# Moving the threshold sums, the mask check, the mask transposes and the last output pieces by a spot or a tile in a hand-written interleave

## The chip, the cores and the metric

The program runs on one core of one Trainium2 chip. The time is device microseconds for one execution of the whole program. TensorE is called PE here, VectorE DVE, ScalarE ACT, GpSimd POOL, and SyncE (which only issues DMAs) SP.

## What is computed

The reference takes x of shape (4, 1024, 1024). For each of the four batches it builds a 0/1 matrix from the largest 10240 entries of an outer product times a softmax of x, with the diagonal excluded. This matrix, not x, is the input of a mixture of experts (8 experts, the two best per row, width 128, LoRA of rank 16), and x is added at the end. Cut to what matters:

```python
adj = emb_s * emb_t * softmax(x, axis=-1) / sqrt(1024)
adj[:, diag, diag] = -inf
_, idx = top_k(adj.reshape(4, 1024*1024), 10240)
m = zeros.at[rows, idx].set(1.0).reshape(4, 1024, 1024)
scores = softmax(m @ G);  value, indices = top_k(scores, 2)
gated = silu(m @ gate_w) * (m @ up_w)            # per expert
out = sum over experts of w * (gated @ down_w + (m @ lora_A) @ lora_B)
return x + out
```

## The kernel before

**Two overlapping jobs.** The program is written engine by engine, with semaphores between the engines, and each engine carries out its list strictly in order. After a prologue (weights are cut in two float16 parts, batch 0's matrix is found), a loop runs over batches n = 0 to 3. In it, 23 tiles of 128 routed rows pass through the experts, and between the steps of these tiles the engines do the work that finds the matrix of batch n + 1.

**One tile i.** POOL gathers 128 rows of the matrix by an indirect DMA (`gather`, three tiles ahead) and writes 128 result rows by another (`put_out`, three tiles behind). PE does `first_layer(i)` (16 matmuls, L676), `turn_x(i+2)` (8 transposes, L663), `turn_g(i-1)` (L687), `second_layer(i-2)` (8 matmuls in two halves, L699 to L702). ACT does `silu(i)` (L840), `store_xt(i+2)` (L835), `store_y(i-2)` in two halves (L848). DVE does `gate(i)` (L1336 to L1344) and `store_gt(i-1)` (L1352). There are two buffers for y: `store_y(i)` waits until the rows of tile i-2 have been put, and `second_layer` waits for `store_y` of the tile before.

**The spots.** Between the steps of tile i every engine has numbered places. A pair such as `(18, 1)` in a table names tile 18, place 1 of the engine that reads the table. On PE, place 0 follows `first_layer(i)`, place 1 `turn_x(i+2)`, place 2 `turn_g(i-1)`, and place 3 `second_layer(i-2)`. On DVE, place 0 is ahead of `gate(i)`, place 1 behind it, place 2 behind `store_gt(i-1)`. On ACT, place 0 follows `store_xt(i+2)`, place 1 the first half of `store_y(i-2)`, place 2 the second.

**What is placed.** Three rounds of counting (k = 1, 2, 3) narrow a threshold. DVE and ACT each count a part (`count`, L1004 and L791), PE adds over the partitions (`sum_count`, L569 and L571; table `SUM_AT`), DVE computes the next threshold (`aim`; `AIM_AT`). POOL and DVE then find the values just below (`below_third` L479, `take_best` L1022), DVE makes the matrix in eight chunks (`make_mask`, L1060), PE adds up its counts (`sum_mask`, L562; `MASK_SUM_AT`), and DVE compares the total (`check_mask`, L1151; `CHECK_AT`) and signals `mask_ready`. PE then transposes the eight chunks (`turn_mask`, L625; `TURN_AT`) through the one PSUM bank pd, ACT copies each out (`store_mt`, L828; `STORE_MT_AT`), PE multiplies each with the router's matrix (`score`, L632), with chunk c's score behind chunk c+1's transpose. After the last score DVE routes (`choose`, which also waits for `mask_stored`; then `rank` on PE, L642), and the gathers of the next batch can start.

**SP and the output pieces.** In batches 1 to 3 the output of the batch before is assembled in 16 pieces: SP loads a piece of x and its two result rows (L362, L364), POOL adds them (`sum_piece`, L526 and L529; `PIECE_AT` says at which tile), SP stores the piece (L371). There are two piece buffers, so SP loads piece j only when the store of piece j-2 has landed. SP's list is one line too: store j-2, load j, and so on. At one point of it stands `move_mask(n+1)`: it waits for `mask_ready`, loads x of the batch after (4 MB, eight DMAs, L326 or L382), and stores the matrix for the gathers (2 MB, L386, `mask_stored`).

In POOL's tile i the order is gather, `put_out(i-3)`, then the piece.

```python
for j in range(PIECES + NC):          # PIECES = 16, NC = 2 buffers
    if j >= NC:
        store_piece(n - 1, j - NC)
    if j < PIECES:
        load_piece(n - 1, j)
    if more and j == PIECES_FIRST + NC - 1:
        move_mask(n + 1)
```

Of the kernel before, what the change touches and what calls it, by code (L numbers as in the profile page):

```python
# [33 lines left out]
def build(nc, x, side, cond, G, gate_w, up_w, down_w, lora_A, lora_B, out):  # L34
# [3 lines left out]
    C = S // P  # L38
# [33 lines left out]
    PIECES, NC = 2 * C, 2  # L72
# [3 lines left out]
    SCALE_AT = {(0, 0): 0, (0, 1): 1, (0, 2): 2, (1, 0): 3, (1, 1): 4, (1, 2): 5, (2, 0): 6, (2, 1): 7}  # L76
    SIDE_SUM_AT = (1, 3)
    DIAG_AT = 3
    AIM_AT = {(2, 2): 1, (5, 1): 2, (8, 0): 3, (10, 1): 4}
    DVE_COUNT_AT = {(3, 1): (1, 0), (3, 2): (1, 1), (4, 0): (1, 2), (5, 2): (2, 0), (6, 0): (2, 1),  # L80
                    (6, 1): (2, 2), (8, 0): (3, 0), (8, 1): (3, 1), (8, 2): (3, 2)}
    ACT_COUNT_AT = {(3, 0): (1, 0), (3, 1): (1, 1), (3, 2): (1, 2), (4, 0): (1, 3), (5, 2): (2, 0),
                    (6, 0): (2, 1), (6, 1): (2, 2), (6, 2): (2, 3), (8, 1): (3, 0), (8, 2): (3, 1),
                    (9, 0): (3, 2), (9, 1): (3, 3)}
    SUM_AT = {(5, 0): 1, (7, 2): 2, (10, 0): 3}
    BELOW_AT = {10: (0, 2), 11: (4,), 12: (6, 7)}
    DVE_BELOW_AT = {(10, 1): 1, (11, 1): 3, (12, 1): 5}
    BEST_AT = {(10, 2): 0, (11, 0): 1, (11, 2): 2, (12, 0): 3, (12, 2): 4, (13, 0): 5, (13, 1): 6, (13, 2): 7}
# [1 line left out]
    RANK_AT = {(15, 0): (0, 1), (15, 1): (2, 3)}  # L90
    PICK_AT, PICK_SUM_AT = (15, 2), (16, 0)
    MASK_AT = {(16, 1): (0, 1), (16, 2): (2, 3), (17, 0): (4, 5), (17, 1): (6, 7)}
    MASK_SUM_AT = (18, 1)
    CHECK_AT = (18, 2)
    TURN_AT = {(19, 0): 0, (19, 2): 1, (20, 0): 2, (20, 2): 3, (21, 0): 4, (21, 2): 5, (22, 0): 6, (22, 2): 7}
    STORE_MT_AT = dict(TURN_AT)
    MAX_AT = {(19, 2): 0, (20, 0): 1, (20, 1): 2, (20, 2): 3, (21, 0): 4, (21, 2): 5, (22, 0): 6, (22, 2): 7}


    PIECE_AT = {**{j + 1: j for j in range(9)}, **{j + 4: j for j in range(9, PIECES)}}  # L100
    PIECES_FIRST = 14

    with ExitStack() as ctx:
        def sb(name, shape, dt):
# [821 lines left out]
        def _(dve):  # L926
# [127 lines left out]
            def make_mask(n, chunks):  # L1054
                if chunks[0] == 0:
                    dve.wait_ge(summed, SUMS * n + COUNTS + 2)
                    V.tensor_scalar(now, total, 0.5, None, ALU.mult)
                    dve.drain()
                for c in chunks:
                    V.tensor_scalar(mask[:, c * S:(c + 1) * S], v[:, c, :], now, None,  # L1060
                                    ALU.is_ge, ALU.add, accum_out=row_count[:, c:c + 1])
                if chunks[-1] == C - 1:
                    dve.drain()
                    V.tensor_reduce(one_cnt, row_count, AX.X, ALU.add).then_inc(dve_counted, 1)
# [112 lines left out]
            def largest_norms():  # L1177
                dve.wait_ge(squared, 3 * E + 2)
                V.tensor_reduce(norms[:, 0:1], squares[:, 0:2 * E + 1], AX.X, ALU.max)
                V.tensor_reduce(norms[:, 1:2], squares[:, 2 * E + 1:3 * E + 2], AX.X, ALU.max)  # L1180
                dve.drain()
                V.tensor_tensor(norm_rows, ident[:, :].unsqueeze(1).to_broadcast([P, 2, P]),
                                norms.unsqueeze(2).to_broadcast([P, 2, P]), ALU.mult).then_inc(norms_ready, 1)
# [189 lines left out]
            for q in range(C):  # L1373
                take_best(0, q)
                if q in (1, 3):
# [4 lines left out]
            dve.wait_ge(consts_ready, 1)  # L1380
            V.tensor_tensor(lower, expert_no.unsqueeze(1).to_broadcast([P, E, E]),
                            expert_no.unsqueeze(2).to_broadcast([P, E, E]), ALU.is_lt)
            largest_norms()
            make_mask(0, range(0, 4))
            make_scales()
            make_mask(0, range(4, C))
            check_mask(0)
            for e in range(E):
                cut_low(e)
# [4 lines left out]
            for n in range(B):  # L1394
                more = n + 1 < B

                def between(i, spot):
# [5 lines left out]
                    if here in SCALE_AT:  # L1403
                        scale_rows(n + 1, SCALE_AT[here])
                    if here in AIM_AT:
                        aim(n + 1, AIM_AT[here])
                    if here in DVE_COUNT_AT:
# [66 lines left out]
```

## Time and profile before

| | value |
|---|---|
| time, median of 3 runs | 838.9 us (837.68 to 840.19) |
| the profiled execution's own time | 837.68 us, span 836.0 us |
| PE busy | 519.3 us, 62% of the span |
| DVE busy | 519.3 us, 62% |
| ACT busy | 455.4 us, 54% |
| POOL busy | 390.5 us, 47% |

The span is the time from the first instruction to the last in one profiled execution. A busy share says how much of it an engine worked. Here no engine is above two thirds, so the time is made of waits between engines that carry out fixed lists. Such a profile is read from the timeline: at each wait the row says for how long the engine idled and who released it.

### The profile page before, as it was taken

Reading aid. Unit: us, or ns where it says so; the run is one execution under the profiler, and the core shown is the slowest. Engines: PE = TensorE matmul, PEld = TensorE weight load, DVE = VectorE, ACT = ScalarE, POOL = GpSimd, SP = SyncE. Lnnn points to the kernel's source line nnn. Section 1 sums busy time; section 2 is a strip of 40 time slices with the busy share of each in tenths; the row PEclk is TensorE's granted clock in tenths of the full one; section 3 lists DMA queues with packets and bytes.
Section 4 is the critical chain, followed back from the end, with each engine's and each line's share of the span. In section 5 each row is a group of like instructions: output and inputs, shape, how many; then the busy total and the mean of one; then the engine's idle time right before and its main releaser. Section 6 shows DMA issues by size and latency. Waiting matters only on the chain.

```text
span 836.0 us, 14614 instructions
## 1 busy us (share of the span) xinstructions
PE 519.3 (62%) x4178; PEld 354.1 (42%) x4178; DVE 519.3 (62%) x1242; ACT 455.4 (54%) x655; POOL 390.5 (47%) x337
## 2 busy tenths in 40 slices
PE   0211375289878853788787817887778368788810
PEld 0200364156545532455454414554555155455500
DVE  5768799586688465866885576747761623324335
ACT  6686387658734564387444553875445245455410
POOL 7123200234473113477885124878871157767510
PEclk9755599599999895899999967999989779999965
DMA  8980340114232913478478625585677248758569
GB/s 315 358 233 0 120 183 26 46 49 163 87 126 85 344 39 120 128 244 299 155 251 273 270 90 161 205 288 182 208 260 325 76 135 272 261 199 269 192 246 367
DMA packets 80443, 159.93 MB, mean 191 GB/s; under 512 B 22889, under 2 KB 32105, under 8 KB 79856
## 3 DMA queue, kind: packets, MB, share of 16 engines
q1 hardware_dynamic: 59760, 108.60, 37.7%
q0 software_dynamic: 20608, 50.37, 17.4%
q8 instruction: 43, 0.70, 0.3%
q14 instruction: 32, 0.26, 0.1%
HBM read 107.53 MB, written 73.40 MB: 216 GB/s over the span
## 4 chain that ended last, share of the span: by engine, by line
PE 20%; DVE 19%; DMA 17%; issue 16%; POOL 14%; ACT 8%; DVEq 3%; SPq 2%; POOLq 1%; ACTq 0%
PE pa L676 6%; DMA out_dram<-piece 6%; DMA piece<-put_rows 5%; DVE mask L1060 3%; DMA xg<-mask_rows,where 3%; ACT mask L791 3%; POOL piece L526 3%; POOL piece L529 3%; DVE w L1166 2%; PE pb L663 2%; DMA w<-put_rows 2%; ACT t_row L828 2%; PE pd L625 2%; POOL xg L509 2%; PE pc L702 2%
## 5 line engine op out<-in xcount | busy, mean ns | idle before, releaser
L676 PE MATMUL pa<-w,xt 128*128 x1472 | 198.6, 290 | 1.0 <-issue 0.9
L848 ACT ACTIVATE y<-pc,where 128x512 f32<-128x512 f32 x184 | 125.3, 687 | 99.3 <-PE pc L702 91.1
L676 PEld LDWEIGHTS pa<-w,xt 128*128 128x128 f16 x1472 | 148.9, 101 | 58.2 <-issue 12.2
L517 POOL DMA_INDIRECT put_rows<-y,where x92 | 92.5, 1006 | 158.5 <-ACT y L848 136.7
L509 POOL DMA_INDIRECT xg<-mask_rows,where x92 | 99.1, 1077 | 124.5 <-DVEq L1328 95.3
L1336 DVE SCALAR_TENSOR_TENSOR g_full<-pa,where,s_act 128x144 f32<-128x144 f32 x92 | 33.5, 364 | 198.3 <-ACT s_act L840 197.9
L835 ACT ACTIVATE xt<-pb 128x1024 f16<-128x1024 f16 x92 | 94.2, 1024 | 110.0 <-PE pb L663 107.4
L663 PE MATMUL pb<-ident,xg 128*128 128x128 f16 x736 | 61.1, 230 | 78.5 <-DMA xg<-mask_rows,where 57.4
L663 PEld LDWEIGHTS pb<-ident,xg 128*128 128x128 f16 x736 | 48.5, 104 | 90.3 <-DMA xg<-mask_rows,where 64.2
L840 ACT ACTIVATE s_act<-pa,small 128x128 f32<-128x128 f32 x92 | 33.8, 368 | 84.1 <-PE pa L676 84.1
L701 PE MATMUL pc<-wd,gt 128*128 x184 | 76.2, 414 | 0.0
L702 PE MATMUL pc<-lb,gt 128*128 x184 | 76.2, 414 | 0.0
L700 PE MATMUL pc<-wd,gt 128*128 x184 | 75.8, 412 | 0.0
L699 PE MATMUL pc<-wd,gt 128*128 x184 | 75.3, 409 | 0.1
L526 POOL TENSOR_TENSOR piece<-piece 128x512 f32<-128x512 f32 x48 | 61.2, 1274 | 26.5 <-DMA piece<-put_rows 25.9
L791 ACT ACTIVATE mask<-v,small 128x1280 f16<-128x1280 f32 x48 | 65.1, 1356 | 8.0 <-POOL v L465 5.1
L529 POOL TENSOR_TENSOR piece<-piece 128x512 f32<-128x512 f32 x48 | 62.6, 1305 | 3.8
L1344 DVE TENSOR_TENSOR g_parts<-g_full,g_parts 128x144 f16<-128x144 f32 x92 | 48.2, 524 | 7.2 <-issue 0.4
L931 DVE TENSOR_REDUCE small<-v 128x1 f32<-128x1024 f32 x32 | 38.5, 1213 | 13.3 <-DMA v<-in_x_dram 12.9
L1004 DVE TENSOR_SCALAR_CACHE_REDUCE mask<-v,small 128x1024 f16<-128x1024 f32 x36 | 44.9, 1273 | 2.7 <-POOL v L465 2.1
L951 DVE SCALAR_TENSOR_TENSOR v<-v,small,t_row 128x1024 f32<-128x1024 f32 x32 | 44.6, 1430 | 0.7
L1352 DVE COPY gt<-pb 128x384 f16<-128x384 f16 x92 | 32.2, 351 | 18.8 <-PE pb L687 16.9
(208 smaller groups left out, 870.9 us busy)
## 6 DMA issues: line engine op xcount, KB each, us to landing
piece<-put_rows SPq DMA_DIRECT2D x96, 256.0 KB
v<-in_x_dram SPq DMA_DIRECT2D x40, 512.0 KB, 9.3
piece<-in_x_dram SPq DMA_DIRECT2D x48, 256.0 KB
out_dram<-piece SPq DMA_DIRECT2D x48, 256.0 KB, 4.1
mask_rows<-mask SPq DMA_DIRECT2D x4, 2048.0 KB, 16.5
w<-put_rows SPq DMA_DIRECT2D x16, 512.0 KB, 9.7
w<-in_L_ffn_gate_w_dram SPq DMA_DIRECT2D x8, 512.0 KB, 10.2
w<-in_L_ffn_up_w_dram SPq DMA_DIRECT2D x8, 512.0 KB, 8.3
```

The source lines that it names most:

```text
L509: pool.indirect_dma_start(out=xg[:, g % NX, :], out_offset=None, in_=mask_rows[n % 2], in_offset=bass.IndirectOffsetOnAxis(ap=mask_row[n][ ...
L517: pool.indirect_dma_start(out=put_rows[n % 2], out_offset=bass.IndirectOffsetOnAxis(ap=put_row[n][:, i:i + 1], axis=0), in_=y[:, g % NY, : ...
L526: nc.gpsimd.tensor_tensor(piece[:, at, 0, :], piece[:, at, 0, :], piece[:, at, 1, :], ALU.add).then_inc(half_summed, 1)
L529: nc.gpsimd.tensor_tensor(piece[:, at, 0, :], piece[:, at, 0, :], piece[:, at, 2, :], ALU.add).then_inc(summed_piece, 1)
L663: last = pe.transpose(xt_ps[:, t, :], xg[:, g % NX, t * P:(t + 1) * P], ident[:, :])
L676: last = pe.matmul(l1[g % 2], xt[:, g % 2, t, :], w1[:, bass.ds(e, 1), t, k, :].rearrange("p o n -> p (o n)"), start=(t == 0 and k == 0), ...
L700: pe.matmul(pc[:, half, :], high, own(wd[:, bass.ds(e, 1), 1, cols]), start=False, stop=False)
L701: pe.matmul(pc[:, half, :], low, own(wd[:, bass.ds(e, 1), 0, cols]), start=False, stop=False)
L702: pe.matmul(pc[:, half, :], lora, own(lb[:, bass.ds(e, 1), cols]), start=False, stop=True).then_inc(y_done, 1)
L791: nc.scalar.activation(mask[:, cols], v_flat[:, cols], ACT.Sign, bias=t_at[k - 1], scale=-1.0, accum_out=act_cnt[:, p:p + 1]).then_inc(act ...
L835: nc.scalar.activation(xt[:, g % 2, :, :], xt_ps, ACT.Copy).then_inc(xt_ready, 1)
L848: nc.scalar.activation(y[:, g % NY, half * HALF:(half + 1) * HALF], pc[:, half, :], ACT.Copy, scale=y_scale[n][:, i:i + 1]).then_inc(y_rea ...
```

## The change

Only numbers in tables move, and three calls of the prologue change places. Each table entry keeps its work.

```diff
-    AIM_AT = {(2, 2): 1, (5, 1): 2, (8, 0): 3, (10, 1): 4}
+    AIM_AT = {(2, 2): 1, (5, 1): 2, (7, 2): 3, (10, 0): 4}
...
-                    (6, 0): (2, 1), (6, 1): (2, 2), (6, 2): (2, 3), (8, 1): (3, 0), (8, 2): (3, 1),
-                    (9, 0): (3, 2), (9, 1): (3, 3)}
-    SUM_AT = {(5, 0): 1, (7, 2): 2, (10, 0): 3}
+                    (6, 0): (2, 1), (6, 1): (2, 2), (6, 2): (2, 3), (8, 0): (3, 0), (8, 1): (3, 1),
+                    (8, 2): (3, 2), (9, 0): (3, 3)}
+    SUM_AT = {(4, 3): 1, (7, 1): 2, (9, 2): 3}
...
-    MASK_SUM_AT = (18, 1)
-    CHECK_AT = (18, 2)
+    MASK_SUM_AT = (17, 3)
+    CHECK_AT = (18, 1)
...
-    PIECE_AT = {**{j + 1: j for j in range(9)}, **{j + 4: j for j in range(9, PIECES)}}
-    PIECES_FIRST = 14
+    PIECE_AT = {**{j + 1: j for j in range(9)}, **{j + 5: j for j in range(9, PIECES)}}
+    PIECES_FIRST = 13
...
+            make_mask(0, range(0, 4))
             largest_norms()
-            make_mask(0, range(0, 4))
+            make_mask(0, range(4, C))
             make_scales()
-            make_mask(0, range(4, C))
             check_mask(0)
```

`TURN_AT` (PE) had its eight chunks at `(19, 0)`, `(19, 2)`, `(20, 0)` and so on to `(22, 2)`. It now has them at `(18, 3)`, `(19, 1)`, `(19, 3)` and so on to `(22, 1)`. `STORE_MT_AT` (ACT) had the same pairs and now has `(18, 2)`, `(19, 0)`, `(19, 2)` and so on to `(22, 0)`. The last seven pieces are added one tile later, at tiles 14 to 20.

**SP, while batch 1's tiles run.** Here piece 13 is the store and piece 15 the load; v is x of the later batch, and the last two stores are pieces 14 and 15:

```order
+L329 DMA small<-in_fside_BxSx_0_dram 128x8 [waits mask_ready]
+L326 DMA v<-in_x_dram 128x1024 x8
+L386 DMA mask_rows<-mask 128x8192 [waits xt_turned]
 L371 DMA out_dram<-piece 128x512 [waits summed_piece]
 L362 DMA piece<-in_x_dram 128x512 [waits piece_stored1]
 L364 DMA piece<-put_rows 128x512 x2
-L329 DMA small<-in_fside_BxSx_0_dram 128x8 [waits mask_ready]
-L326 DMA v<-in_x_dram 128x1024 x8
-L386 DMA mask_rows<-mask 128x8192 [waits xt_turned]
 L371 DMA out_dram<-piece 128x512 [waits summed_piece] x2
```

The store of piece 13 and the load of piece 15 now stand behind the x loads and the matrix store, and the load still waits for the landing of that piece store.

**PE, tile 18, before.** The sum over the mask's counts (L562) stands behind tile 18's first layer and `turn_x(20)`:

```order
L676 MATMUL pa<-w,xt 128x272
L663 MATMUL pb<-ident,xg 128x128 [waits xt_ready,gathered2]
L663 MATMUL pb<-ident,xg 128x128 x7
L562 MATMUL pm<-small,ones 128x1 [waits dve_counted]
L687 MATMUL pb<-ident,g_parts 128x128 [waits gt_ready,g_ready]
```

**PE, tile 18, in the changed kernel.** The same sum, behind tile 17's second layer:

```order
L702 MATMUL pc<-lb,gt 128x512
L562 MATMUL pm<-small,ones 128x1 [waits dve_counted]
L667 TENSOR_LOAD where
L667 ISA x2
L676 ISA [waits g_ready,xt_ready]
```

The first layer of tile 18 now waits in PE's list for DVE's last mask chunk.

**PE, tile 20, before.** The transposes of two chunks (L625) and the scores behind them (L632) stand between the first layer and the second layer (L699):

```order
L625 MATMUL pd<-ident,mask 128x128 [waits mt_ready,mask_ready]
L625 MATMUL pd<-ident,mask 128x128 x7
L632 MATMUL pm<-gr_parts,t_row 128x24 [waits mt_ready]
L632 MATMUL pm<-gr_parts,t_row 128x24 x7
L663 MATMUL pb<-ident,xg 128x128 [waits xt_ready,gathered1]
L663 MATMUL pb<-ident,xg 128x128 x7
L687 MATMUL pb<-ident,g_parts 128x128 [waits gt_ready,g_ready]
L687 MATMUL pb<-ident,g_parts 128x128 x2
L625 MATMUL pd<-ident,mask 128x128 [waits mt_ready,mask_ready]
L625 MATMUL pd<-ident,mask 128x128 x7
L632 MATMUL pm<-gr_parts,t_row 128x24 [waits mt_ready]
L632 MATMUL pm<-gr_parts,t_row 128x24 x7
```

**PE, tile 20, in the changed kernel.** From `turn_x(22)` to the second layer:

```order
L663 MATMUL pb<-ident,xg 128x128 [waits xt_ready,gathered1]
L663 MATMUL pb<-ident,xg 128x128 x7
L625 MATMUL pd<-ident,mask 128x128 [waits mt_ready,mask_ready]
L625 MATMUL pd<-ident,mask 128x128 x7
L632 MATMUL pm<-gr_parts,t_row 128x24 [waits mt_ready]
L632 MATMUL pm<-gr_parts,t_row 128x24 x7
L687 MATMUL pb<-ident,g_parts 128x128 [waits gt_ready,g_ready]
L687 MATMUL pb<-ident,g_parts 128x128 x2
L699 ISA [waits y_ready,gt_ready]
```

One of the tile's two chunks now stands behind the second layer, so that a second layer and a first layer lie between the transposes in turn.

## Rows read from the trace of the kernel before

**Rows 1.** Timeline of PE and ACT, tiles 20 and 22 of batch 1: start, length, instruction.

```profile
459.54 0.61 PE L625 MATMUL pd<-ident,mask 128*128 128x128 f16 x8 [1.95 <-ACT t_row L828]
...
469.63 2.02 PE L676 MATMUL pa<-w,xt 128*128 x16
471.58 0.61 PE L625 MATMUL pd<-ident,mask 128*128 128x128 f16 x8
...
472.23 0.33 PE L687 MATMUL pb<-ident,g_parts 128*128 128x128 f16 x3
...
474.04 0.38 PE L699 MATMUL pc<-wd,gt 128*128 x1
...
475.54 0.38 PE L702 MATMUL pc<-lb,gt 128*128 x1
477.62 0.36 PE L632 MATMUL pm<-gr_parts,t_row 128*128 128x24 bf16 x8 [1.69 <-ACT t_row L828]
...
476.55 1.01 ACT L828 ACTIVATE t_row<-pd 128x1024 f16<-128x1024 f16 x1
```

**Rows 2.** Timeline of PE and DVE around the check in tile 18 of batch 1.

```profile
442.74 0.38 PE L562 MATMUL pm<-small,ones 128*128 128x1 f32 x2 [2.19 <-DVE small L1064]
...
442.90 0.36 DVE L1336 SCALAR_TENSOR_TENSOR g_full<-pa,where,s_act 128x144 f32<-128x144 f32 x1
...
444.26 0.15 DVE L1151 TENSOR_SCALAR small<-pm 128x1 f32<-128x1 f32 x1
```

**Rows 3.** SP's timeline in batch 1; DMA view of 447 to 475 us (median us to landing last).

```profile
445.63 0.33 SPq L362 DMA_DIRECT2D piece<-in_x_dram  x1
...
447.72 5.82 SPq L326 DMA_DIRECT2D v<-in_x_dram  x8
453.58 0.64 SPq L386 DMA_DIRECT2D mask_rows<-mask  x1
...
mask_rows<-mask SPq DMA_DIRECT2D x1, 2048.0 KB, 17.0
out_dram<-piece SPq DMA_DIRECT2D x2, 256.0 KB, 17.9
```

**Rows 4.** Timeline: a piece on POOL, a put and who waits, batch 1's rank.

```profile
450.78 1.26 POOL L526 TENSOR_TENSOR piece<-piece 128x512 f32<-128x512 f32 x1 [0.66 <-DMA piece<-put_rows]
...
794.08 0.96 POOL L517 DMA_INDIRECT put_rows<-y,where  x1 [2.83 <-ACT y L848]
...
797.35 1.26 ACT L848 ACTIVATE y<-pc,where 128x512 f32<-128x512 f32 x2 [1.82 <-DMA put_rows<-y,where]
...
481.70 0.21 PE L642 MATMUL pm<-mask,before 128*128 128x72 f16 x1 [1.81 <-DVE mask L1233]
```

**Rows 5.** Timeline around the first sum (batch 0) and the third sum (batch 1).

```profile
190.67 2.02 PE L676 MATMUL pa<-w,xt 128*128 x16
...
192.31 0.20 ACT L791 ACTIVATION_READ_ACCUMULATOR mask<-v,small 128x1 f32 x1
...
387.29 0.38 PE L699 MATMUL pc<-wd,gt 128*128 x1
...
391.67 0.39 PE L571 MATMUL pm<-small,minus_half 128*128 128x4 f32 x2 [0.52 <-ACT mask L791]
...
398.42 1.23 DVE L1022 MAX8 small<-t_row 128x8 f32<-128x1024 f32 x1 [2.58 <-POOL t_row L479]
```

**Rows 6.** Timeline of DVE and ACT in the prologue.

```profile
80.23 0.16 DVE L1179 TENSOR_REDUCE small<-small 128x1 f32<-128x17 f32 x1
...
81.12 1.28 DVE L1060 TENSOR_SCALAR_CACHE_REDUCE mask<-v,small 128x1024 f16<-128x1024 f32 x1
...
85.93 0.42 DVE L1188 TENSOR_REDUCE small<-pd 128x2 f32<-128x256 f32 x1
...
88.65 1.11 ACT L805 ACTIVATE w<-pa,small 128x1024 f16<-128x1024 f32 x1 [11.96 <-DVEq L1211]
...
97.17 1.02 ACT L828 ACTIVATE t_row<-pd 128x1024 f16<-128x1024 f16 x1 [4.36 <-PE pd L625]
```

More of the change, by code:

```diff
@@ L92, in build @@
     MASK_AT = {(16, 1): (0, 1), (16, 2): (2, 3), (17, 0): (4, 5), (17, 1): (6, 7)}
-    MASK_SUM_AT = (18, 1)
-    CHECK_AT = (18, 2)
-    TURN_AT = {(19, 0): 0, (19, 2): 1, (20, 0): 2, (20, 2): 3, (21, 0): 4, (21, 2): 5, (22, 0): 6, (22, 2): 7}
-    STORE_MT_AT = dict(TURN_AT)
+    MASK_SUM_AT = (17, 3)
+    CHECK_AT = (18, 1)
+    TURN_AT = {(18, 3): 0, (19, 1): 1, (19, 3): 2, (20, 1): 3, (20, 3): 4, (21, 1): 5, (21, 3): 6, (22, 1): 7}
+    STORE_MT_AT = {(18, 2): 0, (19, 0): 1, (19, 2): 2, (20, 0): 3, (20, 2): 4, (21, 0): 5, (21, 2): 6, (22, 0): 7}
     MAX_AT = {(19, 2): 0, (20, 0): 1, (20, 1): 2, (20, 2): 3, (21, 0): 4, (21, 2): 5, (22, 0): 6, (22, 2): 7}
-    PIECE_AT = {**{j + 1: j for j in range(9)}, **{j + 4: j for j in range(9, PIECES)}}
-    PIECES_FIRST = 14
+    PIECE_AT = {**{j + 1: j for j in range(9)}, **{j + 5: j for j in range(9, PIECES)}}
+    PIECES_FIRST = 13
     with ExitStack() as ctx:
```

## The prediction, made before the changed kernel had run

> **What bounds the kernel now.** I read the busy table first: no engine is above 62%, so I look for chains of waits, not for load. The chain that ended last then shows the same succession in batches 0, 1 and 2: the counting, the mask and its check, eight transposes, the routing, and then gathers and new tiles. So I went to the timeline of that stretch. "Check" means the start of L1151, and batch 1 means the loop pass in which batch 2's matrix is found.
>
> *Turning stage.* Each of tiles 19 to 22 transposes two chunks through one PSUM bank. In tile 20 PE idles 1.95 us before the second transpose, because ACT still has `silu`, `store_xt` and the first chunk's copy ahead [rows 1]. At the end the last copy stands behind both halves of `store_y(20)`, and PE idles 1.69 us before the last score [rows 1]. From the check at 444.26 [rows 2] to the end of the last score at 477.98 [rows 1] pass 33.7 us. Routing begins there, and nothing else of the next batch can.
>
> *What else ends in that stretch.* The x loads are issued from 447.72; the matrix store is issued at 453.58 and lands 17.0 us later, at 470.6 [rows 3]. Routing needs it, and today it has 7 us to spare.
>
> **The change, part by part.** I add up shifts against the profiled execution (837.68 us).
>
> *1. Turning, where nothing blocks it.* From the rows of tile 22, a start-to-start step is 1.95 us for a first layer, 0.65 for a transpose with a score behind it (471.58 to 472.23), so about 0.44 for eight transposes alone, and 0.2 for `turn_g`. The second layer takes 1.72 (474.04 to 475.54, plus one step of 0.22) [rows 1]. In the new order ACT's copy of one chunk lies beside a second layer, that of the other beside a first layer, so both idle times go. A tile then costs 1.95 + 0.44 + 0.65 + 0.2 + 1.72 + 0.65 = 5.6 us. ACT needs 4.8 us in it and DVE about 4, so they fit. `mask_ready` and chunk 0 take 1.6 us after the check. Tiles 19 and 20 take 11.2, tile 21 (without `turn_x`) 5.2, and tile 22 up to the last score 4.9. The score ends 22.9 us after the check instead of 33.7. What is late next is the matrix store: x is issued about 1.6 us after the check, and 22.9 us passed from there to the landing (447.72 to 470.6), with piece 15's 0.8 MB queued ahead [rows 3]; I take 22, so it lands 23.6 after the check. Routing can start 24 us after the check instead of 34: **-10 us** per batch. Bounds: -6 (PE's clock drops as it does in some tiles now, or DVE waits for x) and -11.
>
> *2. The mask sum ahead of tile 18's first layer.* Now DVE's check comes 1.52 us after the sum's start [rows 2], since tile 18's first layer was done long before. Changed, PE holds that layer until DVE's last chunk is counted. Behind the sum (0.38) come the layer (2.0), `silu` (0.4), and then `gate(18)`, which now stands ahead of the check (442.90 to 444.26 with a 0.27 us copy in it, so 1.1 to 1.2) [rows 2]: 4.4 us with the latencies between. The check moves by **+2.9 us** per batch. Bounds: +2.4, and +4.5 if the layer runs at the lower clock after PE's idle time.
>
> *3. Sums 1 and 3.* In batch 0 PE reaches the place of sum 1 at 190.67, while ACT's last count ends at 192.51 [rows 5]. With the sum's 0.4 us, tile 5's first layer starts 2.2 us late, and ACT and DVE pass this on to the later counts. Batches 1 and 2 wait for gathers in tiles 5 to 8, which I expect to swallow it. Sum 3 is dearer: PE reaches its new place at 387.29 and the counts end about 391.6 [rows 5]. ACT's counts start one place earlier, and end about 0.9 us sooner, so PE stalls 3.4 to 3.9 us ahead of `second_layer(7)`, and tile 10's layer and gate follow. DVE had 2.58 us of waiting for POOL there [rows 5], which takes up part. Sum 2 costs nothing where its counts are already in. Carried to the check: **+2.0** in batch 0, **+1.2** in 1, **+1.0** in 2 (no piece is added at tile 13 now, which gives POOL some air). Bounds for each: 0 and +4.
>
> *4. Piece 15 behind the matrix.* This is the term that decides. `load_piece(15)` waits until piece 13's store has landed, and that store is now issued behind 4 MB of x and the 2 MB matrix on the same queue. Today two piece stores are queued right behind the matrix store: they land 17.9 us after issue, so after it [rows 3]. Count from the check, in batch 1: matrix landed 23.6; piece 13's store 24.7; load of piece 15 issued, and added from 5.2 us later (445.63 to 450.78, [rows 3, 4]), so from 29.9; two additions to 32.5. Until then POOL stands in tile 20's place, and `put_out(18)` is behind it. From a put's start to the `store_y` that waits for it pass 3.3 us (794.08 to 797.35) [rows 4]: `store_y(20)` starts at 35.8. `second_layer(21)` waits for it, and `rank` stands behind that on PE: two halves of y 1.3, the second half layer 0.9, rank 0.4, so 38.4. Before, rank ended at 482.1, which is 37.8 after the check [rows 4, 2]. So the whole gain of part 1 is lost in batches 1 and 2, and a little more: **+0.6** in batch 1. Batch 2 gives **+1.0**, by the same sum without the small side load. Bounds: -2 and +4 each.
>
> The Trainium skill, page "DMA: Bandwidth & Descriptors", section "Queues, rings and completion order", says that descriptors on one engine start in ring order but that completion is not FIFO per issuing engine. By that a small store could report early. The row speaks for landing behind; the result of the other reading is rival A.
>
> *5. Prologue.* `make_scales` moves behind all eight masks. Four masks take 4.8 us (81.12 to 85.93), and the norms, which lay in the wait for a sum (80.23 to 80.9), now take their own 0.7. ACT's cuts start 5.65 us later than 88.65. ACT had 4.36 us idle before its first chunk copy at 97.17 [rows 6]. So that copy, and the chain of weight cuts behind it, is **+1.3 us** late. The wait for the mask's sum is now hidden by the scales, but that moves the check by only 0.2. Bounds: 0 and +2.
>
> *6. Batch 3.* It finds no matrix; its pieces 9 to 15 come one tile later, the last right ahead of the final puts: **+1.0** (0 to +2.5).
>
> Sum: 1.3 (prologue); batch 0: -10 + 2.9 + 2.0 = -5.1; batch 1: 2.9 + 1.2 + 0.6 = 4.7; batch 2: 2.9 + 1.0 + 1.0 = 4.9; batch 3: 1.0. Together **+6.8 us**: 844.5 by the profiled execution, which lies 1.2 below the median of the runs, so **845.7** for the median.
>
> **The rivals.** *A, faster: piece 13's store lands early.* If it passes the matrix in the queue, or piece 15 otherwise comes by tile 20, batches 1 and 2 get the -10 as batch 0 does: 1.3 - 5.1 - 5.9 - 6.1 + 1.0 = -14.8, or 824. It decides at the point where piece 15 is added less than 20 us after the check. For it: POOL has slack in tile 20. Against: the 17.9 us of [rows 3], and that the load's wait is in SP's own list. It is the case on the other side of no change.
>
> *B, the moved sums cost nothing* (part 3 is 0, as DVE and POOL have enough slack in tiles 10 to 17): 6.8 - 4.2 = +2.6, or 841.5. For it: DVE's 2.58 us wait. Against: DVE is otherwise busy without a break there.
>
> *C, batch 0's turning gain is half lost,* because x lands too late for DVE's maxima or PE's clock is low after the longer wait in tile 18: +5, or 851. For it: the second idle time, before tile 18's layer, grows by some 3 us; against: in the new order PE has no idle time within tiles 19 to 22.
>
> **How the numbers follow.** The forecast (841.5 to 850) has a chance of 0.55, A 0.11, B 0.14, C with longer blocks 0.20. The range must hold B, the forecast and C with the bounds of parts 3 and 4: 837 to 856. It leaves out A and little more. About 0.3%, or 2.5 us, is what a measurement of this kernel can tell from no change, so faster is below 836.4 and slower above 841.4. Faster: A and a little of B, 0.12. Same: most of the lower half of B and the low tail of the forecast, 0.12. Slower: 0.76.
>
> **What would show it.** Part 1: in batch 0, a last score about 23 us after the check and routing held by the matrix store, with no wait of PE for `store_mt` in tiles 19 to 22. Part 2: a wait of PE at L562 in tile 17 and the check 4.4 us behind it. Part 3: PE waiting at L571 for ACT in tiles 4 and 9, and sum 3 ahead of the second layer. Part 4: POOL idle for some 17 us or more before the addition of piece 15, released by its DMA, and `rank` 38 us after the check in batches 1 and 2. Part 5: ACT's first chunk copy about 1.3 us later. The prediction is wrong if POOL adds piece 15 without a long wait, or if the stretch from check to rank shortens in batch 1.

## The result, and the profile of the changed kernel

| | before | changed |
|---|---|---|
| time, median of 3 runs | 838.9 us (837.68 to 840.19) | 862.33 us (860.84 to 862.92) |
| span of the profiled execution | 836.0 us | 861.1 us |
| mean granted clock of PE | 0.849 | 0.822 |

The ratio is 1.0275, with a 95% interval of 1.0244 to 1.0307: the change makes the kernel some 23 us slower. The forecast was 845.7, in a range of 837 to 856. The direction was right, the size was not. The kernel before took between 828.9 and 841.1 us in 28 later executions, so a single execution can differ by more than the 0.3% that the prediction took for noise. Times compare undisturbed executions; only the trace of the run with twelve products, below, is of one 1.5% above the fastest of its kernel, so its batches are compared with one another.

Three rows of the changed kernel's page have grown most. Columns: busy us, mean ns of one, idle time ahead and its releaser.

```profile
L840 ACT ACTIVATE s_act<-pa,small 128x128 f32<-128x128 f32 x92 | 33.8, 367 | 135.6 <-PE pa L676 134.4
...
L699 PE MATMUL pc<-wd,gt 128*128 x184 | 76.3, 415 | 27.4 <-ACT y L848 27.1
...
L526 POOL TENSOR_TENSOR piece<-piece 128x512 f32<-128x512 f32 x48 | 61.3, 1277 | 57.4 <-DMA piece<-put_rows 55.5
```

POOL's wait for pieces was 26.5 us before, ACT's wait for the first layer 84.1. To place the loss I cut the span at two events per batch: the check (start of L1151) and `rank` (start of L642). All times are starts in the two timelines, or differences of them. Differences under some 2 us between two traces are not safely the edit's; the section on the experiments shows why.

| batch whose matrix is found | from the last `rank` to the check: before, changed | from the check to `rank`: before, changed |
|---|---|---|
| 1 (found in batch 0) | 128.2, 136.8 | 37.4, 27.9 |
| 2 (found in batch 1) | 136.2, 145.4 | 37.4, 41.8 |
| 3 (found in batch 2) | 135.5, 145.6 | 36.7, 38.7 |

The first `rank` moved from 142.5 to 144.0, and what follows the last `rank` fell from 182.1 to 180.9. So the 25.1 us are, but for rounding, 1.5 (prologue) + 8.7 + 9.2 + 10.0 (ahead of the check) - 9.4 + 4.4 + 2.0 (behind it) - 1.2 (batch 3). The forecast had 1.3 + 4.9 + 4.1 + 3.9 - 10 + 0.6 + 1.0 + 1.0 = 6.8. Most of the gap, 15 of 18 us, lies ahead of the check.

**Around the check.** Timelines of PE, ACT and DVE in batch 1, tiles 17 and 18. The rows of before are [rows 2].

```profile
447.12 0.16 DVE L1064 TENSOR_REDUCE small<-small 128x1 f32<-128x8 f32 x1
...
447.33 0.59 PE L562 MATMUL pm<-small,ones 128*128 128x1 f32 x2 [5.84 <-DVE small L1064]
448.79 3.81 PE L676 MATMUL pa<-w,xt 128*128 x16 [0.87 <-issue]
...
452.63 0.37 ACT L840 ACTIVATE s_act<-pa,small 128x128 f32<-128x128 f32 x1 [10.42 <-PE pa L676]
...
454.14 0.15 DVE L1151 TENSOR_SCALAR small<-pm 128x1 f32<-128x1 f32 x1
```

PE waits 5.84 us for DVE's total, as foreseen. But the first layer behind it takes 3.81 us, not 2.02, and the check comes 7.02 us after the total was started, not 1.74. The windows say why (length, busy time of PE, PEld, DVE, ACT, POOL with counts, then granted clock, DMA share, GB/s):

```profile
444.00:446.00 2.00, 0.00 (x0) 0.00 (x0) 1.93 (x5) 0.00 (x0) 1.77 (x3) 0.99 0.58 193
446.00:449.00 3.00, 0.80 (x4) 0.70 (x4) 1.50 (x4) 0.00 (x0) 2.03 (x2) 0.50 0.87 279
449.00:452.00 3.00, 3.00 (x15) 1.96 (x15) 0.00 (x0) 0.00 (x0) 1.96 (x2) 0.50 0.29 84
```

PE idles through 444 to 446, then the granted clock is 0.50, the lower level of 1.2 GHz, and PE works all of 449 to 452 at it.

**After the check.** Batch 0 has no pieces; its last score (PE) and the first reading of the scores (DVE) follow the check at 280.85 like this:

```profile
304.71 0.35 PE L632 MATMUL pm<-gr_parts,t_row 128*128 128x24 bf16 x8
...
305.55 0.35 DVE L1217 TENSOR_REDUCE mask<-pm 128x64 f32<-128x192 f32 x1
```

The score ends 24.2 us after the check, against 33.6 in the same batch before, and no transpose in tiles 19 to 22 waits for `store_mt`. The reading follows with no wait for the matrix store, which the prediction had expected to hold it. Batch 1 has pieces. SP, the matrix store in the DMA view (its last number is us from issue to landing), POOL, ACT and PE there:

```profile
455.71 4.51 SPq L326 DMA_DIRECT2D v<-in_x_dram  x8
460.27 0.57 SPq L386 DMA_DIRECT2D mask_rows<-mask  x1
460.88 0.71 SPq L371 DMA_DIRECT2D out_dram<-piece  x1
477.69 0.33 SPq L362 DMA_DIRECT2D piece<-in_x_dram  x1
...
mask_rows<-mask SPq DMA_DIRECT2D x1, 2048.0 KB, 16.8
...
482.70 1.26 POOL L526 TENSOR_TENSOR piece<-piece 128x512 f32<-128x512 f32 x1 [18.71 <-DMA piece<-put_rows]
484.04 1.26 POOL L529 TENSOR_TENSOR piece<-piece 128x512 f32<-128x512 f32 x1
485.45 0.99 POOL L517 DMA_INDIRECT put_rows<-y,where  x1 [0.15 <-issue]
...
491.61 1.27 ACT L848 ACTIVATE y<-pc,where 128x512 f32<-128x512 f32 x2 [14.66 <-DMA put_rows<-y,where]
...
492.55 0.61 PE L699 MATMUL pc<-wd,gt 128*128 x1 [14.20 <-ACT y L848]
...
495.93 0.27 PE L642 MATMUL pm<-mask,before 128*128 128x72 f16 x1
```

This is the chain that part 4 described. The store of piece 13 is issued behind the matrix, piece 15's loads 16.8 us later, POOL idles 18.71 us, `put_out(18)` stands behind it, `store_y(20)` waits for that put, `second_layer(21)` for `store_y`, and `rank` stands behind it. Against the check at 454.14 the pieces' addition starts at 28.6, `store_y(20)` at 37.5 and `rank` at 41.8; the scores were ready to be read at 478.66, 24.5 after the check.

### The profile page after: what moved, and what is told of

It is laid out like the page before. It is cut to its first block, busy times and chain, and to the rows that moved or that the text cites. A ratio compares the mean times of both kernels' runs of the same rounds, so it can differ in the third digit from the quotient of the medians.

```text
span 861.1 us, 14614 instructions
## 1 busy us (share of the span) xinstructions
PE 534.7 (62%) x4178; PEld 365.4 (42%) x4178; DVE 521.0 (61%) x1242; ACT 454.5 (53%) x655; POOL 390.8 (45%) x337
## 4 chain that ended last, share of the span: by engine, by line
PE 23%; DVE 18%; DMA 16%; issue 14%; ACT 11%; POOL 9%; DVEq 4%; SPq 3%; POOLq 1%; ACTq 0%
PE pa L676 8%; ACT mask L791 7%; DMA out_dram<-piece 6%; DMA piece<-put_rows 3%; DMA xg<-mask_rows,where 3%; DVE mask L1060 3%; PE pb L663 2%; DMA put_rows<-y,where 2%; DVE w L1166 2%; PE pc L699 2%; PE pc L702 2%; PE pc L700 2%; PE pc L701 2%; ACT y L848 2%; DMA w<-put_rows 2%
## 5 line engine op out<-in xcount | busy, mean ns | idle before, releaser
L676 PE MATMUL pa<-w,xt 128*128 x1472 | 211.1, 300 | 5.7 <-issue 4.8
L676 PEld LDWEIGHTS pa<-w,xt 128*128 128x128 f16 x1472 | 152.3, 104 | 66.5 <-issue 16.9
L1336 DVE SCALAR_TENSOR_TENSOR g_full<-pa,where,s_act 128x144 f32<-128x144 f32 x92 | 33.6, 365 | 208.7 <-ACT s_act L840 190.2
L699 PE MATMUL pc<-wd,gt 128*128 x184 | 76.3, 415 | 27.4 <-ACT y L848 27.1
L663 PEld LDWEIGHTS pb<-ident,xg 128*128 128x128 f16 x736 | 51.0, 106 | 66.4 <-DMA xg<-mask_rows,where 38.9
L1344 DVE TENSOR_TENSOR g_parts<-g_full,g_parts 128x144 f16<-128x144 f32 x92 | 52.9, 575 | 7.2 <-issue 0.4
L951 DVE SCALAR_TENSOR_TENSOR v<-v,small,t_row 128x1024 f32<-128x1024 f32 x32 | 42.8, 1375 | 0.6
L782 ACT ACTIVATE v<-v,small 128x1024 f32<-128x1024 f32 x32 | 36.4, 1141 | 7.4 <-DVE small L931 7.3
```

The source lines that it names most:

```text
L663: last = pe.transpose(xt_ps[:, t, :], xg[:, g % NX, t * P:(t + 1) * P], ident[:, :])
L676: last = pe.matmul(l1[g % 2], xt[:, g % 2, t, :], w1[:, bass.ds(e, 1), t, k, :].rearrange("p o n -> p (o n)"), start=(t == 0 and k == 0), ...
L699: pe.matmul(pc[:, half, :], high, own(wd[:, bass.ds(e, 1), 0, cols]), start=True, stop=False)
```

## The experiments

Totals are medians of paired runs on the same chip; the reference is the kernel before there, between 836.3 and 838.3 us. Stretches are between starts of L1151 and L642 as above; gate 5 is the start of L1336 of tile 5, and so on.

**How far two traces differ where no edit stands.** The kernel before and the run of part 1 alone have the same instructions up to tile 18 of batch 0. Windows of 204 to 208 us, columns as above, first the kernel before, then the run of part 1:

```profile
204.00:208.00 4.00, 3.81 (x13) 1.80 (x14) 2.98 (x15) 2.34 (x6) 1.63 (x2) 0.61 0.41 153
...
204.00:208.00 4.00, 3.93 (x26) 2.50 (x26) 3.09 (x15) 2.57 (x5) 1.78 (x3) 1.00 0.41 153
```

The granted clock fell in one and not in the other, and gate 8 comes 67.8 us after the first `rank` in the one and 65.8 in the other. The clock of the same code is thus not the same in every execution. So a difference of 1 or 2 us between stretches of two traces can be this and not the edit, and the main statements below rest on larger ones or on rows at the edit's own place.

### Part 1 alone

```diff
-    TURN_AT = {(19, 0): 0, (19, 2): 1, (20, 0): 2, (20, 2): 3, ...
-    STORE_MT_AT = dict(TURN_AT)
+    TURN_AT = {(18, 3): 0, (19, 1): 1, (19, 3): 2, (20, 1): 3, ...
+    STORE_MT_AT = {(18, 2): 0, (19, 0): 1, (19, 2): 2, (20, 0): 3, ...
```

> The kernel before with the new tables for the transposes and their copies alone (TURN_AT, STORE_MT_AT). The prediction's part 1: the stretch from check to rank shortens by 8 to 10 us in each of batches 0, 1 and 2, limited by the landing of the matrix store, so 810 to 815 us. Rival (the transposes gain only where the tile before them was already held up, as in the changed kernel, where the check came 8 to 10 us later): the check-to-rank stretch shortens, but the tiles behind it lose what it gains, and the time is 825 to 839.

Measured: 814.38 us, ratio 0.9726 (0.969 to 0.9761), the fastest kernel of this study. From check to `rank` pass 31.2, 29.8 and 29.1 us. So the turning order gives 6 to 8 us per batch, in all three batches, while the pieces stay where they were. It is less than the 10 forecast: in batch 0 the last score ends 27.5 us after the check, and the first transpose starts 2.6 us after it, against 24.2 and 1.2 in the changed kernel, whose check stands one place earlier in DVE's list. DVE's first reading of the scores in batch 1 shows what is late next, here 26.6 us after the check at 434.90:

```profile
461.49 0.36 DVE L1217 TENSOR_REDUCE mask<-pm 128x64 f32<-128x192 f32 x1 [1.09 <-DMA mask_rows<-mask]
```

### Part 3 alone: all three sums, with aims and counts

```diff
-    AIM_AT = {(2, 2): 1, (5, 1): 2, (8, 0): 3, (10, 1): 4}
+    AIM_AT = {(2, 2): 1, (5, 1): 2, (7, 2): 3, (10, 0): 4}
-    SUM_AT = {(5, 0): 1, (7, 2): 2, (10, 0): 3}
+    SUM_AT = {(4, 3): 1, (7, 1): 2, (9, 2): 3}
```

and `ACT_COUNT_AT` with its third round one place earlier.

> The kernel before with the threshold sums, DVE's aims and ACT's third counts moved alone (SUM_AT, AIM_AT, ACT_COUNT_AT). The prediction's part 3 said +4.2 us in all: 843. What the trace of the changed kernel suggests (gates of tile 11 later by 4.5, 5.8 and 6.3 us than the routing before them, of tile 17 by about 4.5): +4.5 in each of batches 0, 1 and 2, so 851 to 854. If it is the other edits that delay the check, 839 to 843.

Measured: 854.97 us, ratio 1.0205 (1.0168 to 1.0241), +18.2 us. The check comes 7.5, 5.5 and 6.8 us later after the last `rank` than before, where part 3 had 2.0, 1.2 and 1.0. This is the largest single error of the forecast. Of the 7.5 in batch 0 some 2 may be chance: the changed kernel and the run without part 4 have the same edits ahead of gate 8 there, and it comes 69.1 and 70.9 us after the first `rank`, against 72.1 here.

### Part 2 alone: the mask's sum and the check

```diff
-    MASK_SUM_AT = (18, 1)
-    CHECK_AT = (18, 2)
+    MASK_SUM_AT = (17, 3)
+    CHECK_AT = (18, 1)
```

> The kernel before with the mask's sum at (17, 3) and the check at (18, 1) alone. The prediction's part 2 said +2.9 us a batch, 847.6. The trace of the changed kernel suggests +4.1 to +4.5 a batch, since tile 18's first layer runs at half the granted clock behind the wait: 851 to 853. Rival: with the transposes still at (19, 0) the later check is partly covered, since PE still has a second and a first layer to do ahead of the first transpose: 841 to 845.

Measured: 845.66 us, ratio 1.0129 (1.0059 to 1.02), +8.9 us. From the total (L1064) to the check pass 6.4, 6.8 and 6.6 us against 1.74, so +4.7 to +5.1; part 2 had 2.9 with an upper bound of 4.5. Still the total is near three times 2.9, for two reasons: batch 1 gives 3.5 us back between check and `rank` (33.9 in place of 37.4), and batch 0 was 1.5 us ahead at gate 8 already, before the edit's place, which is not the edit's doing: the granted clock stayed at 1.00 there, where it fell in the kernel before.

### Part 4 alone: the pieces

```diff
-    PIECE_AT = {**{j + 1: j for j in range(9)}, **{j + 4: j for j in range(9, PIECES)}}
-    PIECES_FIRST = 14
+    PIECE_AT = {**{j + 1: j for j in range(9)}, **{j + 5: j for j in range(9, PIECES)}}
+    PIECES_FIRST = 13
```

> The kernel before with the output pieces moved alone (PIECE_AT one tile later from piece 9 on, PIECES_FIRST 13). The prediction's part 4: piece 15 is added only some 30 us after the check, store_y(20) and rank wait for it, and rank comes 38 to 41 us after the check in batches 1 and 2, where it came 37.4 and 36.7: +1 to +4 us each, 841 to 847. Rival A of the prediction (the piece's store lands early): POOL does not wait, 837 to 840.

Measured: 844.34 us, ratio 1.0096 (1.0053 to 1.0138). With the old turning order the pieces' block lengthens check to `rank` in batches 1 and 2 to 43.7 and 41.5 us (before 37.4 and 36.7). POOL's row in batch 1, whose check starts at 443.73:

```profile
474.66 1.25 POOL L526 TENSOR_TENSOR piece<-piece 128x512 f32<-128x512 f32 x1 [17.56 <-DMA piece<-put_rows]
```

### The whole change without part 4, and parts 1 and 4 together

The first is the changed kernel with `PIECE_AT` and `PIECES_FIRST` as before; the second has only the edits of parts 1 and 4.

> The changed kernel with the output pieces put back (PIECE_AT and PIECES_FIRST as before). The theory (piece 15 behind the matrix store eats the transposes' gain): rank comes 28 to 30 us after the check in batches 1 and 2 instead of 41.4 and 38.3, and the time falls by 20 to 25 us, to 837 to 842. Rival (the later check or the sums are what keeps batches 1 and 2 from the gain): the time stays above 850.

> The kernel before with the transposes and the pieces moved, nothing else. If the two edits added up, -22 and +8 us would give 822. The theory: batch 0 keeps its gain of about 8 us, batches 1 and 2 lose theirs, since rank there waits for the put behind piece 15 whatever the transposes do, so rank is 38 to 44 us after the check there and the time is 832 to 838.

Measured: 839.18 us, ratio 1.0029 (0.9989 to 1.0069), without part 4; 835.18 us, ratio 0.9972 (0.9942 to 1.0002), for parts 1 and 4. Without part 4 check to `rank` is 27.8, 28.1 and 28.0 us; with parts 1 and 4 it is 28.6, 42.3 and 39.9. Parts 1 and 4 alone give -22.4 and +7.6, which would add to -14.7; together they give -1.4. So the two don't add: the block of part 4 has a time of its own after the check, and it takes away whatever the turning gained in batches 1 and 2.

### The first and the third sum apart

The first kernel has only `SUM_AT` with `(4, 3): 1` in place of `(5, 0): 1`. The second has only sum 3 at `(9, 2)`, its aim at `(10, 0)` and ACT's third round one place earlier.

> The kernel before with the first threshold sum alone moved, from (5, 0) to (4, 3) on PE. The prediction had +2 us for batch 0 and nothing for batches 1 and 2, 838 to 840 in all. Rival (the lower clock behind PE's wait and the late aim hit every batch): about +2 to +3 in each, 843 to 846.

> The kernel before with the third threshold sum at (9, 2), the aim behind it at (10, 0) and ACT's third counts one place earlier, sums 1 and 2 as before. The theory: most of the +17 us of all the moved sums is here, since second_layer(7) and the first layer of tile 10 wait for ACT's last count: +3 to +4 in each batch, 846 to 849. Rival (DVE's wait for POOL covers it, as the prediction had it): +1.5 in each, 840 to 842.

Measured: 843.26 us, ratio 1.0068 (1.0045 to 1.0091), for sum 1; 843.06 us, ratio 1.0079 (1.0044 to 1.0115), for sum 3. Sum 1 brings gate 5 1.7 us later in batch 0, but 4.6 and 5.3 in batches 1 and 2, where I had expected the gathers to swallow it. PE in batch 1, first with sum 1 moved, last the same layer of the kernel before:

```profile
362.89 0.59 PE L571 MATMUL pm<-small,minus_half 128*128 128x4 f32 x2 [2.60 <-ACT mask L791]
364.67 3.81 PE L676 MATMUL pa<-w,xt 128*128 x16 [1.19 <-issue]
...
359.37 2.33 PE L676 MATMUL pa<-w,xt 128*128 x16
```

So the wait is followed by a layer at the lower clock here too. The gathers then take up a part: in the kernel before PE waits 2.24 us for `xg` behind this layer, and not with sum 1 moved. The stretch up to the check grows by 0.8, 2.5 and 2.8 us. The 0.8 is too small, since the clock did not fall ahead of gate 8 in this trace; against the run of part 1 alone, where it did not fall either, batch 0 gives 2.7. Sum 3 adds 3.3, 2.7 and 3.9. With 2.7 for sum 1 in batch 0 the two make 6.0, 5.2 and 6.7 of the 7.5, 5.5 and 6.8 us of all three sums, so little is left for sum 2, which was not run alone.

### PE kept half busy ahead of the mask's sum

The edits of part 2, and in `between`, ahead of `sum_mask`:

```diff
+                        for _ in range(12):
+                            pe.matmul(pd[:, :], wd[:, 0, 0, 0:P], wd[:, 0, 0, 0:512], ...)
                         sum_mask(n + 1)
```

> The moved mask sum and check, as in the run of part 2 alone, and twelve more matrix products ahead of the sum (128x512, from constant weights into a bank whose content nobody reads then), about 2.6 us of work while DVE still counts. Theory: tile 18's first layer is long (3.4 to 3.8 us in place of 2.0) because PE stood idle ahead of the sum and its granted clock fell. Then the layer takes 2.0 to 2.3 us here, the check comes some 5.0 us after the count of the mask's rows in place of 6.7, and the kernel is 3 to 5 us faster than part 2 alone: about 841. Rival: the layer is long for its place (after the sum, with other readers of the banks), or the products delay the sum: check still 6.7 us behind, 845 to 848.

Measured: 842.82 us, ratio 1.0047 (1.0008 to 1.0085). PE in batch 0 (L749 are the added products):

```profile
263.50 2.75 PE L749 MATMUL pd<-wd 128*128 128x512 f16 x12
269.36 0.38 PE L562 MATMUL pm<-small,ones 128*128 128x1 f32 x2 [3.11 <-DVE small L1066]
270.22 3.41 PE L676 MATMUL pa<-w,xt 128*128 x16 [0.47 <-issue]
```

The layer still took 3.4 us here and 3.7 in batch 1, so the forecast of 2.0 to 2.3 failed in these two: PE had still idled 3.11 us behind the products in batch 0, and 1.55 and 0.91 us around the sum in batch 1. In batch 2 the products ended just as DVE's total came, the granted clock stayed at 1.00, and the forecast held:

```profile
620.79 0.38 PE L562 MATMUL pm<-small,ones 128*128 128x1 f32 x2
...
621.94 2.22 PE L676 MATMUL pa<-w,xt 128*128 x16 [0.77 <-issue]
```

From the total to the check pass 6.0, 6.7 and 5.2 us. Within one trace the layer is thus short where PE had hardly idled, at the same place in the list.

### PE kept busy all the way

The same with 24 products ahead of the sum and 4 behind it.

> Part 2 alone again, with 24 extra matrix products (5.2 us) ahead of the mask's sum and 4 behind it, so that PE stands idle for less than 1 us ahead of tile 18's first layer (it was idle for 1.6 us ahead of the sum and 0.9 behind it with twelve products, and the layer then took 3.7 us at a granted clock of 0.5). Theory of the clock: the granted clock stays at 1.0, the layer takes 2.0 to 2.3 us in all three batches, and the time from the count of the mask's rows to the check falls from 5.9 to 6.8 us to 4.5 to 5.3; total 840 to 842. Rival: the layer is as long as before although PE was kept busy, 844 or more: then the drop comes from something else in that stretch.

Measured: 842.24 us, ratio 1.0074 (1.0044 to 1.0103). PE in batch 0 with part 2 alone, and last the window of 270 to 273 us (granted clock 0.50):

```profile
268.09 0.59 PE L562 MATMUL pm<-small,ones 128*128 128x1 f32 x2 [5.70 <-DVE small L1064]
268.94 3.81 PE L676 MATMUL pa<-w,xt 128*128 x16 [0.26 <-issue]
...
270.00:273.00 3.00, 3.00 (x18) 2.12 (x16) 0.00 (x0) 0.21 (x1) 0.00 (x0) 0.50 0.02 5
```

and with the products (L749 and L752 are added, so DVE's total is L1068 there), with the same window (granted clock 1.00):

```profile
263.82 5.34 PE L749 MATMUL pd<-wd 128*128 128x512 f16 x24
269.71 0.38 PE L562 MATMUL pm<-small,ones 128*128 128x1 f32 x2 [0.55 <-DVE small L1068]
269.96 1.02 PE L752 MATMUL pd<-wd 128*128 128x512 f16 x4
270.82 2.19 PE L676 MATMUL pa<-w,xt 128*128 x16
...
270.00:273.00 3.00, 3.00 (x24) 1.95 (x25) 0.00 (x0) 0.00 (x0) 0.00 (x0) 1.00 0.03 5
```

The layer takes 2.19 us here and 2.02 in batches 1 and 2. So PE's idle time, by way of the granted clock, makes the layer long, not its place. From total to check pass 5.1 and 5.9 us in batches 0 and 2 (6.4 and 6.6 without the products), although 0.9 us of products now stand between sum and layer. In batch 1 it is 7.5: the 24 products run until 447.9 there, past the total at 445.82, so they cost what they give. The forecast of 4.5 to 5.3 us from total to check thus held in batch 0 alone. The totals, 842.24 here and 845.66 for part 2 alone, have overlapping intervals; it is the rows that decide.

### The same at the third sum

The edits of sum 3 alone, and 20 products ahead of `sum_count` at `(9, 2)`.

> The third sum alone moved (as in its own run), with 20 extra matrix products (4.3 us) on PE ahead of it, where PE waits 4.3 us for ACT's counts in batches 0 and 2 (2.1 in batch 1). Theory of the clock: the wait itself costs little, and part of the price is the lower granted clock behind it (second-layer products 0.43 us apart in place of 0.22, next first layer 2.6 us in place of 2.0, together some 2 us). With the products the steps stay 0.22, and gate 11 comes 1.5 to 2 us earlier than in the sum's own run in batches 0 and 2 (it was 3.3 and 3.5 later than before); batch 1 gains nothing, as the products outlast the wait there. Total 840 to 842 against 843. Rival: the wait alone is the price, gate 11 stays 3.3 us late, 843 or more.

Measured: 840.68 us, ratio 1.0034 (1.0007 to 1.0061). PE in batch 0 with sum 3 alone:

```profile
219.41 0.59 PE L571 MATMUL pm<-small,minus_half 128*128 128x4 f32 x2 [4.26 <-ACT mask L791]
219.86 0.59 PE L699 MATMUL pc<-wd,gt 128*128 x1
...
221.52 0.63 PE L699 MATMUL pc<-wd,gt 128*128 x1
...
223.22 3.20 PE L676 MATMUL pa<-w,xt 128*128 x16
```

and with the products:

```profile
213.33 4.48 PE L743 MATMUL pd<-wd 128*128 128x512 f16 x20
217.79 0.36 PE L571 MATMUL pm<-small,minus_half 128*128 128x4 f32 x2
218.01 0.38 PE L699 MATMUL pc<-wd,gt 128*128 x1
...
218.87 0.38 PE L699 MATMUL pc<-wd,gt 128*128 x1
...
219.74 2.02 PE L676 MATMUL pa<-w,xt 128*128 x16
```

From the sum to the end of the first layer pass 7.0 us without the products and 4.0 with them, although the sum comes no sooner after gate 8 (8.8 us and 9.1). From gate 8 to the check pass 63.6 and 60.3 us; the kernel before has 60.4. So in batch 0 the whole price of sum 3 is the lower clock behind the wait. In batches 1 and 2 the same stretch is 64.5 and 66.6 us, about as in sum 3's own run (64.8 and 67.4, before 62.5 and 62.0). The clock stays at 1.00 and the layer takes 2.02 us there too, so that sum to end of layer is 4.0 us in both, in place of 6.4 and 7.1. But the products start behind a wait of PE for `xg` (1.06 and 2.61 us) and run past the end of ACT's counts: the sum comes 2.1 and 2.6 us later after gate 8 than in sum 3's own run, and that takes back most of it. So in these two batches the run does not tell the wait's price from the clock's. The totals, 840.68 here and 843.06 for sum 3 alone, have overlapping intervals.

### Piece 13's store ahead of the 6 MB

Parts 1 and 4 together, with `move_mask` between `store_piece(13)` and `load_piece(15)`:

```diff
                             store_piece(n - 1, j - NC)
+                        if more and j == PIECES_FIRST + NC:
+                            move_mask(n + 1)
                         if j < PIECES:
                             load_piece(n - 1, j)
-                        if more and j == PIECES_FIRST + NC - 1:
-                            move_mask(n + 1)
```

> Turning and pieces changed together, but piece 13's store is issued ahead of the 6 MB, and only the loads of piece 15 behind them. It splits the long wait of POOL. Theory: two parts add up, the store that lands behind the matrix and then the load's own 4 to 5 us; without the first, the load is queued behind the matrix and POOL adds piece 15 about 1 us after the matrix has landed in place of 5.4: rank 37 to 38 us after the check in batch 1 and 35 to 36 in batch 2 (42.0 and 39.5 with the store behind), total about 827. Rival A's rule (a small transfer is served beside the large ones): piece 15 comes within 12 us, rank about 30 us after the check in both, total 813 to 816.

Measured: 829.06 us, ratio 0.9869 (0.9806 to 0.9932). SP and POOL in batch 1, whose check starts at 436.76:

```profile
437.77 0.34 SPq L371 DMA_DIRECT2D out_dram<-piece  x1
...
444.94 0.67 SPq L386 DMA_DIRECT2D mask_rows<-mask  x1
445.65 0.48 SPq L362 DMA_DIRECT2D piece<-in_x_dram  x1
446.17 1.50 SPq L364 DMA_DIRECT2D piece<-put_rows  x2
...
464.43 1.26 POOL L526 TENSOR_TENSOR piece<-piece 128x512 f32<-128x512 f32 x1 [16.64 <-DMA piece<-put_rows]
```

The matrix landed at 462.4, so the loads are issued 16.8 us ahead of its landing (0.7 behind it in the run with the store behind), and piece 15 comes only a little earlier: 27.7 us after the check in place of 29.0. So 256 KB loads queued behind 6 MB arrive behind them, whether or not a store has to land first. Check to `rank` is 41.1 and 35.1 us (42.3 and 39.9 with the store behind): batch 2 came out as the theory had it, batch 1 gained only 1.2 us. The rival, a small transfer served beside the large ones, is refuted in both.

### Pieces later, but ahead of the 6 MB

Part 1 and the new `PIECE_AT`; `PIECES_FIRST` stays 14.

> The new turning order and the pieces one tile later, but PIECES_FIRST stays 14: the store of piece 13 and the loads of piece 15 are both issued ahead of the 6 MB. Theory: POOL is blocked by nothing then, and the price is only that x and the matrix are issued after the addition of piece 13 in tile 18, some 5 us later: choosing starts 29 to 31 us after the check and rank follows 3.3 later in batches 1 and 2; total 819 to 824. Rival: the pieces' later places cost by themselves (POOL later in tile 18 to 20), rank as in the run with both (39 to 42), total 833 to 836.

Measured: 822.12 us, ratio 0.9817 (0.9758 to 0.9876). POOL adds piece 15 in batch 1 after a wait of 1.97 us. Check to `rank` is 38.1 and 34.9 us. Choosing starts 34.8 us after the check in batch 1, more than the 29 to 31 expected, and what it waits for is the late matrix:

```profile
465.86 0.36 DVE L1217 TENSOR_REDUCE mask<-pm 128x64 f32<-128x192 f32 x1 [2.83 <-DMA mask_rows<-mask]
```

The total is as expected since the check itself came early (132.6 us after the last `rank` in place of 136.2). Of the two edits of part 4, the order in SP's list is thus the dear one, 13 us against 8: with both 835.2, with the later pieces alone 822.1, with neither 814.4.

### The prologue alone

`largest_norms` between the two groups of masks and `make_scales` behind all of them.

> Prologue's order alone. Theory of part 5: +1.3 us, 838 by a reference of 836.7, with the routing of batch 0 that much later and nothing else moved. Rival: the later norms are hidden and nothing is lost (within 0.5), or it is the other way round and the mask's earlier sum gains 0.5.

Measured: 836.92 us, ratio 1.0001 (0.9969 to 1.0034). In the trace ACT's first chunk copy starts at 98.54 in place of 97.17 [rows 6] and the first `rank` at 144.0 in place of 142.5. So the edit costs 1.5 us in the stretch, but the totals cannot tell it from nothing.

## Why the prediction was wrong, step by step

**The method.** I read the timeline around each edit and carried each delay to the next event. For waits and orders this held. It failed where it priced work behind a wait at the duration that work had in the rows of before, at the upper clock, and where it counted on the gathers to hide a delay. That hit parts 2 and 3, which together missed 15 us: from total to check, part 2's own stretch, 5.6 in the three batches, the rest ahead of it, part 3's, 9.4.

*Part 1 (turning): mechanism right, size near.* Forecast -10, measured -9.4 in batch 0 of the changed kernel; the last score came 24.2 us after the check (22.9 forecast), the choosing at 24.7 (24.0). The matrix store, which the sum had as the limit, was not it there. Without part 4 all three batches gain about as forecast, 9.5, 9.4 and 8.7 us; with the turning alone it was 6.2, 7.6 and 7.6.

*Part 2 (mask sum): mis-sized.* The chain was the one described, but the layer was put at 2.0 us and took 3.3, 3.8 and 3.8. The layer at the lower clock was named as the bound of +4.5, and it was the case in every batch: +4.2, +5.3 and +4.8 us from total to check in the changed kernel, so two of the three lie beyond the bound. The 3 us by which the idle time grows stood in rival C, but the sum did not use them.

*Part 3 (sums): this step failed.* "Batches 1 and 2 wait for gathers in tiles 5 to 8, which I expect to swallow it" is refuted by the run of sum 1 alone: gate 5 comes 4.6 and 5.3 us later there, and the gathers swallow only a part, as the check still comes 2.5 and 2.8 later. The delay itself was larger than the 2.2 us of batch 0, with a first layer of 3.81 us behind it in batch 1. For sum 3 the stall was nearly right (3.4 to 3.9 us forecast; 3.90, 3.70 and 5.02 in the changed kernel), but not what followed: eight second-layer products and a first layer at the lower clock, 3.0 us in batch 0. All three sums alone cost 7.5, 5.5 and 6.8 us against 2.0, 1.2 and 1.0, and in the changed kernel 4.5, 3.9 and 5.2 are left for them. How much of this the clock makes is shown for sum 3 in batch 0 only.

*Part 4 (piece 15 behind the matrix): mechanism right, some 3 us short.* Up to the additions the sum was even 1.3 us too long (28.6 us after the check, 29.9 forecast). Then the put's start to `store_y` was put at 3.3 us by [rows 4] and took 6.2. That row was one of the fast ones: puts of the kernel before took 3.7 to 16.8 us from issue to landing, 9.7 in the median. And from `store_y` to the end of `rank` 4.6 passed in place of 2.6, with the second layer's products 0.42 us apart, again behind a PE that had idled 14.20 us: `rank` ended at 42.1, not 38.4. Batch 2 gave +2.0 against +1.0. The Trainium skill, page "DMA: Bandwidth & Descriptors", section "Queues, rings and completion order", also says that a semaphore increment lands only after every earlier write of the same DMA engine. Piece 15's loads, issued 0.6 us after the matrix had landed at 477.06, agree with that.

*Part 5 (prologue): right.* +1.5 in the trace against +1.3.

*Part 6 (batch 3): not seen.* -1.2 us against +1.0. What follows the last `rank` is 180.4 to 183.0 us in most runs that leave the pieces alone and 178.4 in one, so neither number stands out of the scatter.

*The rivals.* A (a gain) is refuted by POOL's 18.71 us and by the run with piece 13's store ahead. B (sums cost nothing) is the opposite of what happened. C named a right cause, PE's clock after the longer wait in tile 18, but not what it does: it was to halve batch 0's turning gain, and that came nearly whole, while the clock made the check late in all three batches.

**What adds up.** Alone, the parts give -22.4 (turning), +18.2 (sums), +8.9 (mask sum), +7.6 (pieces) and +0.6 (prologue), together +13; the change costs 23. Most of the difference is the loss between parts 1 and 4: with their joint -1.4 the sum is +26, and the 3 us too many lie within what the intervals of the single runs allow.

## What to carry to other kernels

Before moving an instruction ahead of work that could already run, look at how long its engine then idles: the price is the wait and also the slower work behind it, and only the granted clock of the windows after a similar wait tells how much. A small transfer that an in-order engine needs soon must stand ahead of the large ones in its queue; here POOL could go on only 28 to 31 us after the check whatever the transposes did, and that cancelled gains made beside it rather than adding to them. Here the turning order alone, with every other table as it was, is 2.7% faster than the kernel before.

## What was unexpected of the hardware

The granted clock fell to 0.50 while PE idled 5.84 us, and the layer behind took 3.81 us in place of 2.02. Shorter idle times did it too: in the run with twelve products 3.11 us in batch 0 (3.41 us), and 1.55 and 0.91 us around the small sum in batch 1 (3.69), while 0.77 us in batch 2 did not (2.22). With less than 0.6 us of idle time in the run with 28 products it took 2.19. And the same code does not always get the same clock: 0.61 in the kernel before and 1.00 in another run from 204 to 208 us, 2 us by gate 8. The Trainium skill, page "TensorE: Matmul & The Clock Gate", section "Part 1: The HAM clock gate (the "warmup" mystery)", says that the gate passes half the clock pulses when PE has not been busy; the 0.50 of these windows agrees. Work whose result nobody reads can thus pay for itself: 4.5 us of products in a wait of 4.3 us gave back 3.0 us in batch 0.

What stays open: the share of the second sum, what the clock costs at the sums in batches 1 and 2, and why the put behind piece 15 took 6.2 us. None of these was tried.
